# A graph network kernel whose first tile is rebuilt: loads in order of need, products as parts come, first inputs contiguous

## The chip, the cores and the metric

One core of a Trainium2 chip runs the kernel. The metric is the device time of one launch in microseconds (us), the median of several runs.

## What is computed

Two branches of a graph network share one 4096 x 4096 adjacency matrix, `adj`. One branch starts from `h = relu(layernorm(x))`, the other from `x2`; both have 4096 nodes with 128 features. All values are 32-bit floats.

```
h = maximum(layernorm(x), 0)
def branch(x, a, eps, W, b):
    ax = a @ x
    h = ax + (1.0 + eps[0]) * ax
    for i in range(3):
        h = relu(h @ W[i].T + b[i])
    return h
merged = concatenate((branch(h, adj, eps1, W1, b1), branch(x2, adj, eps2, W2, b2)), axis=1)
return x + merged @ Wm.T + bm
```

Nearly all arithmetic is the two products with `adj`, 4096 x 4096 x 128 each.

## The kernel before, in words

The host cuts `adj` into 8 groups of 512 result rows and each group into 8 tiles. A tile is 128 partitions x 2048 values (1 MB): 4 node blocks (`KB_TILE`), each 512 columns wide. A result of one group and one branch is 128 x 512 and is summed in one PSUM bank over 8 tiles.

To keep accuracy, every 32-bit operand is split into a high part in TensorE's rounded 32-bit type (`fp32r`) and a low part, which is the rest. ScalarE makes the high part by a copy, VectorE makes the low part by subtracting it. Three products stand for one: high tile with high features, high tile with low features, low tile with high features. So a tile costs 12 matmuls of 128x512 for `x2` and 12 for `h`, 24 in all.

The first two groups are worked off together (`first_aggregate`, `ORDER`), since the features still have to be prepared: steps s = 0 to 15, of which the first six take tiles 0, 1, 2 of group 0 and 1 in turn. "Tile s" below means step s. Tiles 0, 1 and 2 come in pieces (`PIECES`: four of 512 columns, two and two of 1024), each with its own load and its own splits; only the last piece of a tile counts up `adj_hi_done` and `adj_lo_done`, the others count up `early_hi_done` and `early_lo_done`. From tile 3 on a tile is one load, one high copy and one low subtraction.

The features come in chunks of 4 node blocks (128 x 512). For a chunk of `x2` ScalarE makes the high part (`split_x2`, L252) and VectorE the low part. For a chunk of `x` VectorE takes the statistics and moments (L440, L447, L450), ScalarE the root (`root_of_variance`, L256), VectorE from it the reciprocal deviation and the shift (`deviations`, L456 to L468, five small instructions), then ScalarE normalizes block by block (`normalize`, L261, four instructions) and copies the high part (`split_h`, L275), and VectorE subtracts (L473).

What orders the work is the order in which each engine's instructions are written; each engine works strictly in that order and waits on semaphores. At the start:

- SP's queue loads x2's chunk 0, pieces 1, 2 and 3 of tile 0, then tile 1's two pieces, chunk 1 of x and x2, tile 2's pieces, and so on.
- ScalarE's own queue loads x's chunk 0 and then piece 0 of tile 0.
- ScalarE: high part of x2's chunk 0, of piece 0, the root, high parts of pieces 1 and 2, `normalize(0)`, `split_h(0)`, high part of piece 3, then tile 1.
- VectorE: statistics, low part of x2, moments, low part of piece 0, `deviations(0)`, low parts of pieces 1 and 2, `split_h(0)`, low part of piece 3, then tile 1.
- TensorE: `WARM` = 10 matmuls on zeros in bf16 (`fill`, into a bank that is not read), then for tile 0 piece by piece: two matmuls per block on the high tile, one on the low tile, a `fill`; after the four pieces the 12 matmuls of `h`.

In DRAM, `x` and `x2` are 128 rows (one per partition) of 16 KB, of which a chunk takes 2 KB each; a tile has 128 rows of 8 KB, of which a piece of tile 0 takes 2 KB each. The ring of tiles in SBUF has 4 slots: tile s is loaded once VectorE is through with tile s - 4.

Of the kernel before, what the change touches and what calls it, by code (L numbers as in the profile page):

```python
# [25 lines left out]
STAGE = 4  # L26
LAYERS = 3
LN_EPS = 1e-5
WARM = 10
X2, H = 0, 1  # L30


def gnn_kernel(nc, adj_tiles, x, x2, x_t, weights_t, biases, eps, out_t):
    GROUPS, TILES = adj_tiles.shape[0], adj_tiles.shape[1]
    KBS = TILES * KB_TILE
    TILE_COLS = KB_TILE * ROWS
# [8 lines left out]
             + [(1, t) for t in range(PAIRED, TILES)])  # L45
    SECOND = TILES + PAIRED
    BATCH_COLS = 2 * KB_TILE
    assert x.shape == (P, KBS * P) and GROUPS * ROWS == x_t.shape[1] and TILES % RING == 0

    with ExitStack() as ctx:  # L50
        def sb(name, shape, dt=F32):
# [5 lines left out]
        def sem(name):  # L57
            return ctx.enter_context(nc.semaphore(name))
# [72 lines left out]
        std_step = sem("std_step")  # L131
        shift_done = sem("shift_done")
        norm_done = sem("norm_done")
        w_hi_done = sem("w_hi_done")
        w_lo_done = sem("w_lo_done")
        scale_done = sem("scale_done")
# [40 lines left out]
        def pieces(s):  # L177

            n = PIECES.get(s, 1)
            return [(p * KB_TILE // n, KB_TILE // n, EARLY.index((s, p)) if p < n - 1 else None) for p in range(n)]  # L180

        def load_piece(queue, s, k, n, early):
            g, t = ORDER[s]
            cols = slice(k * ROWS, (k + n) * ROWS)
            queue.dma_start(adj_raw[:, s % RING, cols], adj_tiles[g, t, :, cols]).then_inc(
                adj_landed[s % RING] if early is None else early_landed[early], 16)

        block = ctx.enter_context(nc.Block())
# [2 lines left out]
        @block.sync  # L191
        def _(sp):
            def load_tile(g, t):

                sp.wait_ge(adj_lo_done, g * TILES + (t - RING + 1))
                sp.dma_start(adj_raw[:, t % RING, :], adj_tiles[g, t]).then_inc(adj_landed[t % RING], 16)

            def load_x2(c):
                if c >= STAGE:
                    sp.wait_ge(x2_hi_done, c - STAGE + 1)  # L200
                    sp.wait_ge(x2_lo_done, c - STAGE + 1)
                sp.dma_start(x2_raw[:, c % STAGE, :], x2[:, c * CHUNK:(c + 1) * CHUNK]).then_inc(x2_landed[c % STAGE], 16)

            def load_x(c):
                if c >= STAGE:
                    sp.wait_ge(norm_done, c - STAGE + 1)
                sp.dma_start(x_raw[:, c % STAGE, :], x[:, c * CHUNK:(c + 1) * CHUNK]).then_inc(x_landed[c % STAGE], 16)

            load_x2(0)
            for piece in pieces(0)[1:]:  # L210
                load_piece(sp, 0, *piece)
            for s in range(1, 2 * TILES):
                if s >= RING:
                    sp.wait_ge(adj_lo_done, s - RING + 1)
                for piece in pieces(s):
                    load_piece(sp, s, *piece)
                for c in {1: (1,), 2: (2, 3), 4: (4, 5), 7: (6, 7)}.get(s, ()):
                    load_x(c)
                if s < TILES:
                    load_x2(s)  # L220
                if s == TILES:
                    sp.dma_start(eps_sb[:, :], eps.to_broadcast([P, 2])).then_inc(small_landed, 16)
                    sp.dma_start(bias[:, :], biases).then_inc(small_landed, 16)
                    sp.dma_start(w_raw[:, :], weights_t).then_inc(w_landed, 16)
            with sp.Fori(2, GROUPS) as g:
                for t in range(TILES):
                    load_tile(g, t)
            sp.wait_ge(y_done, GROUPS)
            sp.dma_start(out_t[:, (GROUPS - 1) * ROWS:(GROUPS - 1) * ROWS + HALVES[0].stop],
                         y_sb[:, HALVES[0]]).then_inc(res_in_y_out, 16)  # L230
# [3 lines left out]
        def _(act):  # L234
# [6 lines left out]
            def split_piece(s, k, n, early):  # L241
                if early is None:
                    act.wait_ge(adj_landed[s % RING], 16 * uses(0, s))
                else:
                    act.wait_ge(early_landed[early], 16)
                if s >= RING:
                    act.wait_ge(tile_used, s - RING + 1)
                cols = slice(k * ROWS, (k + n) * ROWS)
                act.activation(adj_hi[:, s % RING, cols], adj_raw[:, s % RING, cols], ACT.Copy).then_inc(  # L249
                    adj_hi_done if early is None else early_hi_done, 1)  # L250
# [5 lines left out]
            def root_of_variance(n):  # L256
                act.wait_ge(variance_done, n + 1)
                cols = slice(0, batch_cols(n))
                act.activation(root[:, cols], variance[:, cols], ACT.Sqrt).then_inc(root_done, 1)

            def normalize(c):  # L261

                n = batch_of(c)
                first = KB_TILE * BATCHES[n].index(c)
                act.wait_ge(shift_done, n + 1)
                if c >= 2:
                    act.wait_ge(h_lo_done, c - 1)
                for k in range(KB_TILE):
                    cols = slice(k * P, (k + 1) * P)
                    col = slice(first + k, first + k + 1)  # L270
                    last = act.activation(h_full[:, c % 2, cols], x_raw[:, c % STAGE, cols], ACT.Relu,
                                          scale=rstd[:, n % 2, col], bias=shift[:, n % 2, col])
                last.then_inc(norm_done, 1)

            def split_h(c):  # L275
                act.wait_ge(norm_done, c + 1)
                act.activation(chunk(feat_hi, H, c), h_full[:, c % 2, :], ACT.Copy).then_inc(h_hi_done, 1)
# [23 lines left out]
                act.dma_start(out_t[:, rows(g)], y_sb[:, :]).then_inc(res_in_y_out, 16)  # L301


            act.dma_start(x_raw[:, 0, :], x[:, 0:CHUNK]).then_inc(x_landed[0], 16)  # L304
            load_piece(act, 0, *pieces(0)[0])
            act.wait_ge(act_scratch_set, 1)
            act.activation(act_scratch[:, 0:1], act_scratch[:, 1:2], ACT.Sqrt)
            split_x2(0)
            split_piece(0, *pieces(0)[0])
            root_of_variance(0)  # L310
            split_piece(0, *pieces(0)[1])
            split_piece(0, *pieces(0)[2])
            normalize(0)
            split_h(0)
            split_piece(0, *pieces(0)[3])
            split_piece(1, *pieces(1)[0])
            split_piece(1, *pieces(1)[1])
            split_x2(1)
# [76 lines left out]
        def _(dve):  # L395
# [75 lines left out]
            def split_h(c):  # L471
                dve.wait_ge(h_hi_done, c + 1)
                dve.tensor_tensor(chunk(feat_lo, H, c), h_full[:, c % 2, :], chunk(feat_hi, H, c),  # L473
                                  ALU.subtract).then_inc(h_lo_done, 1)
# [7 lines left out]
            deviations(0)  # L482
            split_piece(0, *pieces(0)[1])
            split_piece(0, *pieces(0)[2])
            split_h(0)
            split_piece(0, *pieces(0)[3])
            split_piece(1, *pieces(1)[0])
            split_piece(1, *pieces(1)[1])
            statistics(1)
# [78 lines left out]
        def _(pe):  # L568
# [12 lines left out]
            def fill():  # L581
                pe.matmul(merge_ps[:, :], warm[:, 0:P], warm[:, :], start=True, stop=True)  # L582

            def first_aggregate(s):

                g, t = ORDER[s]
                banks, slot = (first_acc, acc)[g], s % RING
                if g == 0:
                    pe.wait_ge(x2_hi_done, t + 1)
                    pe.wait_ge(x2_lo_done, t + 1)  # L590
                for k, n, early in pieces(s):
                    pe.wait_ge(*((adj_hi_done, s + 1) if early is None else (early_hi_done, early + 1)))
                    add_blocks(X2, t, k, n, False, banks, slot)
                    pe.wait_ge(*((adj_lo_done, s + 1) if early is None else (early_lo_done, early + 1)))
                    mm = add_blocks(X2, t, k, n, True, banks, slot)
                    if s == 0:
                        fill()
                if t == TILES - 1:
                    mm.then_inc(acc_x2_done, 1)
                if g == 0:  # L600
                    pe.wait_ge(h_hi_done, t + 1)
                    pe.wait_ge(h_lo_done, t + 1)
                add_blocks(H, t, 0, KB_TILE, False, banks, slot)
                add_blocks(H, t, 0, KB_TILE, True, banks, slot).then_inc(tile_used, 1)

            def aggregate(g, t):

# [33 lines left out]
            pe.wait_ge(warm_set, 1)  # L641
            for _ in range(WARM):
                fill()
            for s in range(2 * TILES):
                first_aggregate(s)
                if s == SECOND + 1:
                    pe.wait_ge(w_lo_done, 1)
                if SECOND + 1 <= s < SECOND + 1 + LAYERS:
                    layer(0, s - SECOND - 1)
                if s == SECOND + 1 + LAYERS:  # L650
                    merge(0)
# [87 lines left out]
```

## Time and profile before

| | |
|---|---|
| median of 3 runs | 412.87 us (412.34 to 413.25) |
| the profiled execution | 413.45 us |
| its span, first to last instruction | 411.6 us |
| TensorE matmuls busy | 403.0 us, 98% |
| VectorE busy | 241.1 us, 59% |
| ScalarE busy | 184.8 us, 45% |
| read from HBM | 73.93 MB, 185 GB/s over the span |

The profiled execution's own time is 1.85 us longer than its span; that part lies ahead of the first and behind the last instruction. Busy shares are averages over stages that differ; the start, where features are prepared and the first tiles come in, has to be read by itself.

### The profile page before, as it was taken

To read this page: it belongs to the slowest core of one execution; us is meant where nothing else is said; L and a number is where in the kernel's file an instruction comes from. 1 tells how busy PE (TensorE), PEld (TensorE's weight loads), DVE (VectorE), ACT (ScalarE), POOL (GpSimd) and SP (SyncE) were. 2 spreads that over 40 slices of the span, in tenths; PEclk is the share of its full clock that TensorE was granted. 3 is DMA by queue.
4 is the path that set the end of the run, shared out by engine and by line. 5 is a ranking of instruction groups with operands and counts; after the bars stand their busy time and mean duration, and the time that the engine had idled before them with its cause. 6 is when DMAs were issued, how large, how long until landed. Compare 5 with 4: busy or idle time off the path is not lost.

```text
span 411.6 us, 4670 instructions
## 1 busy us (share of the span) xinstructions
PE 403.0 (98%) x1747; PEld 327.8 (80%) x1747; DVE 241.1 (59%) x316; ACT 184.8 (45%) x188; POOL 0.2 (0%) x4
## 2 busy tenths in 40 slices
PE   5999999999999999999999999999999999999996
PEld 2788888888888888888888888888888888888884
DVE  3879973857746608575167554666366562846423
ACT  4769983445435324461425416234163441536112
POOL 0000000000000000000000000000000000000000
PEclk8799999999999999999999999999999999999999
DMA  8998777454455544447373482725725456340100
GB/s 262 412 346 291 277 264 268 168 189 154 161 199 204 195 162 166 193 151 255 102 261 146 115 293 64 292 102 199 260 94 212 148 198 214 119 191 0 51 2 26
DMA packets 15133, 76.20 MB, mean 185 GB/s; under 512 B 1936, under 2 KB 2192, under 8 KB 7312
## 3 DMA queue, kind: packets, MB, share of 16 engines
q1 hardware_dynamic: 12528, 71.44, 47.9%
q10 hardware_dynamic: 2592, 4.59, 3.5%
q8 instruction: 7, 0.11, 0.1%
q14 instruction: 6, 0.05, 0.0%
HBM read 73.93 MB, written 2.10 MB: 185 GB/s over the span
## 4 chain that ended last, share of the span: by engine, by line
PE 97%; DMA 2%; DVE 0%; ACT 0%; ACTq 0%; issue 0%; DVEq 0%
PE acc_x L576 37%; PE acc_h L576 37%; PE layer_ps L576 11%; PE layer_ps L627 8%; PE merge_ps L627 2%; DMA adj_raw<-adj_tiles 2%; PE layer_ps L682 1%; PE merge_ps L582 0%; DVE y_sb L562 0%; ACT adj_hi L249 0%; DVE act_full L557 0%; PE merge_ps L703 0%; PE acc_x L682 0%; PE spare_ps L687 0%; PE merge_ps L687 0%; ACTq L304 0%
## 5 line engine op out<-in xcount | busy, mean ns | idle before, releaser
L400 DVE TENSOR_TENSOR adj_lo<-adj_raw,adj_hi 128x2048 fp32r<-128x2048 f32 x48 | 109.4, 2289 | 60.9 <-ACT adj_hi L239 60.9
L239 ACT ACTIVATE adj_hi<-adj_raw 128x2048 fp32r<-128x2048 f32 x48 | 90.4, 1909 | 27.9 <-issue 25.5
L576 PE MATMUL acc_x<-adj_hi,feat_hi 128*128 128x512 f32 x224 | 87.5, 390 | 0.0
L576 PE MATMUL acc_x<-adj_hi,feat_lo 128*128 128x512 f32 x224 | 87.3, 390 | 0.0
L576 PE MATMUL acc_h<-adj_hi,feat_hi 128*128 128x512 f32 x224 | 87.2, 389 | 0.0
L576 PE MATMUL acc_h<-adj_hi,feat_lo 128*128 128x512 f32 x224 | 87.2, 389 | 0.0
L290 ACT ACTIVATE act_full<-layer_ps,bias 128x512 f32<-128x512 f32 x42 | 28.9, 689 | 101.6 <-PE layer_ps L627 101.4
L576 PE MATMUL acc_h<-adj_lo,feat_hi 128*128 128x512 f32 x224 | 60.1, 390 | 0.0
L576 PE MATMUL acc_x<-adj_lo,feat_hi 128*128 128x512 f32 x224 | 60.0, 389 | 0.0
L407 DVE CAST act_hi<-act_full 128x512 fp32r<-128x512 f32 x56 | 23.7, 424 | 54.9 <-ACT act_full L290 54.9
L576 PEld LDWEIGHTS acc_x<-adj_hi,feat_hi 128*128 128x128 f32 x224 | 42.0, 188 | 9.2
L576 PEld LDWEIGHTS acc_x<-adj_hi,feat_lo 128*128 128x128 f32 x224 | 42.1, 188 | 9.1
L576 PEld LDWEIGHTS acc_h<-adj_hi,feat_hi 128*128 128x128 f32 x224 | 42.1, 188 | 8.8
L576 PEld LDWEIGHTS acc_h<-adj_hi,feat_lo 128*128 128x128 f32 x224 | 42.0, 188 | 8.7
L576 PEld LDWEIGHTS acc_h<-adj_lo,feat_hi 128*128 128x128 f32 x224 | 42.0, 188 | 8.7
L576 PEld LDWEIGHTS acc_x<-adj_lo,feat_hi 128*128 128x128 f32 x224 | 42.0, 188 | 8.7
L427 DVE TENSOR_TENSOR adj_lo<-adj_raw,adj_hi 128x2048 fp32r<-128x2048 f32 (+2 forms) x21 | 37.1, 1780 | 12.6 <-ACT adj_hi L249 12.6
L409 DVE TENSOR_TENSOR act_lo<-act_full,act_hi 128x512 fp32r<-128x512 f32 x56 | 38.8, 693 | 1.9
L249 ACT ACTIVATE adj_hi<-adj_raw 128x2048 fp32r<-128x2048 f32 (+2 forms) x21 | 30.9, 1495 | 4.3 <-DMA adj_raw<-adj_tiles 2.7
L576 PE MATMUL layer_ps<-adj_hi,feat_hi 128*128 128x512 f32 x64 | 27.3, 426 | 3.4 <-ACT adj_hi L249 3.4
L576 PE MATMUL layer_ps<-adj_hi,feat_lo 128*128 128x512 f32 x64 | 25.8, 403 | 0.0
L285 ACT ACTIVATE act_full<-acc_x,agg_scale 128x512 f32<-128x512 f32 x6 | 4.1, 690 | 46.2 <-PE acc_x L576 46.2
(68 smaller groups left out, 249.3 us busy)
## 6 DMA issues: line engine op xcount, KB each, us to landing
adj_raw<-adj_tiles SPq DMA_DIRECT2D x61, 1024.0 KB, 4.8
x_raw<-x SPq DMA_DIRECT2D x15, 256.0 KB, 6.8
adj_raw<-adj_tiles SPq DMA_DIRECT2D x4, 512.0 KB, 8.8
x_res<-x_t ACTq DMA_DIRECT2D x8, 256.0 KB, 3.5
y_t<-y_sb ACTq DMA_DIRECT2D x7, 256.0 KB, 2.7
adj_raw<-adj_tiles SPq DMA_DIRECT2D x3, 256.0 KB, 6.7
w_raw<-weights_t SPq DMA_DIRECT2D x1, 512.0 KB, 7.2
x_raw<-x ACTq DMA_DIRECT2D x1, 256.0 KB, 3.9
```

Source lines behind the costliest of these rows:

```text
L239: act.activation(adj_hi[:, t % RING, :], adj_raw[:, t % RING, :], ACT.Copy).then_inc(adj_hi_done, 1)
L249: act.activation(adj_hi[:, s % RING, cols], adj_raw[:, s % RING, cols], ACT.Copy).then_inc(adj_hi_done if early is None else early_hi_done, 1)
L285: act.activation(act_full[:, b, :], banks[b][:, :], ACT.Copy, scale=agg_scale[:, b:b + 1]).then_inc(act_full_done, 1)
L290: act.activation(act_full[:, b, :], layer_ps[i % 2][b][:, :], ACT.Relu, bias=layer_bias(i, b)).then_inc(act_full_done, 1)
L400: dve.tensor_tensor(adj_lo[:, t % RING, :], adj_raw[:, t % RING, :], adj_hi[:, t % RING, :], ALU.subtract).then_inc(adj_lo_done, 1)
L407: dve.tensor_copy(act_hi[:, b, :], act_full[:, b, :]).then_inc(act_hi_done, 1)
L409: dve.tensor_tensor(act_lo[:, b, :], act_full[:, b, :], act_hi[:, b, :], ALU.subtract).then_inc(act_lo_done, 1)
L427: dve.tensor_tensor(adj_lo[:, s % RING, cols], adj_raw[:, s % RING, cols], adj_hi[:, s % RING, cols], ALU.subtract).then_inc(adj_lo_done i ...
L576: mm = pe.matmul(banks[b][:, :], feat[:, b, kb * P:(kb + 1) * P], rows, start=(kb == 0 and not lo_tile and feat is feat_hi), stop=(kb == K ...
L627: mm = pe.matmul(out, w, a, start=(n == 0), stop=(n == len(parts) - 1))
L682: pe.matmul(tail_layer_ps[i % 2][half], mat(w_raw, layer_mat(i, H)), act_full[:, H, cols], start=True, stop=True).then_inc(tail_h_layer_do ...
```

## The change

Five things are edited.

1. Layout in DRAM: `x` and `x2` are handed over as 8 chunks, each 128 x 512 values contiguous; the first tile is handed over a second time (`adj_first`) as 4 pieces, each 128 x 512 contiguous. The other tiles stay.
2. Loads: all four pieces of tile 0 are issued on SP's queue, in order, behind x2's chunk 0. ScalarE's queue loads x's chunk 0 only.
3. ScalarE's order: high parts of pieces 0, 1 and 2, then the root, then the high part of piece 3, then `normalize` for two blocks, the high part of these two (`split_first_h(0)`), `normalize` for the other two, their high part.
4. VectorE's order: low part of piece 3 ahead of h's low part instead of behind it.
5. TensorE: `WARM` is 13 instead of 10, and a function of its own, `first_tile`, issues the 24 matmuls of tile 0 in another order, with a wait for each part just before its use, and with two fills instead of four.

```
-WARM = 10
+WARM = 13
...
-            queue.dma_start(adj_raw[:, s % RING, cols], adj_tiles[g, t, :, cols]).then_inc(
+            queue.dma_start(adj_raw[:, s % RING, cols], adj_first[k] if s == 0 else adj_tiles[g, t, :, cols]).then_inc(
...
-                sp.dma_start(x2_raw[:, c % STAGE, :], x2[:, c * CHUNK:(c + 1) * CHUNK]).then_inc(x2_landed[c % STAGE], 16)
+                sp.dma_start(x2_raw[:, c % STAGE, :], x2[c]).then_inc(x2_landed[c % STAGE], 16)
...
-                sp.dma_start(x_raw[:, c % STAGE, :], x[:, c * CHUNK:(c + 1) * CHUNK]).then_inc(x_landed[c % STAGE], 16)
+                sp.dma_start(x_raw[:, c % STAGE, :], x[c]).then_inc(x_landed[c % STAGE], 16)
...
-            for piece in pieces(0)[1:]:
+            for piece in pieces(0):
                 load_piece(sp, 0, *piece)
...
-            def normalize(c):
+            def normalize(c, nodes=range(KB_TILE)):
...
-                for k in range(KB_TILE):
+                for k in nodes:
...
-                last.then_inc(norm_done, 1)
+                last.then_inc(norm_done if KB_TILE - 1 in nodes else half_norm_done, 1)
+
+            def split_first_h(half):
+                act.wait_ge(*((half_norm_done, 1) if half == 0 else (norm_done, 1)))
+                cols = slice(half * CHUNK // 2, (half + 1) * CHUNK // 2)
+                act.activation(feat_hi[:, H, cols], h_full[:, 0, cols], ACT.Copy).then_inc(
+                    half_h_hi_done if half == 0 else h_hi_done, 1)
...
-            act.dma_start(x_raw[:, 0, :], x[:, 0:CHUNK]).then_inc(x_landed[0], 16)
-            load_piece(act, 0, *pieces(0)[0])
+            act.dma_start(x_raw[:, 0, :], x[0]).then_inc(x_landed[0], 16)
...
             split_x2(0)
             split_piece(0, *pieces(0)[0])
-            root_of_variance(0)
             split_piece(0, *pieces(0)[1])
             split_piece(0, *pieces(0)[2])
-            normalize(0)
-            split_h(0)
+            root_of_variance(0)
             split_piece(0, *pieces(0)[3])
+            normalize(0, range(KB_TILE // 2))
+            split_first_h(0)
+            normalize(0, range(KB_TILE // 2, KB_TILE))
+            split_first_h(1)
             split_piece(1, *pieces(1)[0])
...
             split_piece(0, *pieces(0)[2])
+            split_piece(0, *pieces(0)[3])
             split_h(0)
-            split_piece(0, *pieces(0)[3])
...
-                    if s == 0:
-                        fill()
...
+            def first_tile():
+
+                def add(b, feat, adj, nodes):
+                    for kb in nodes:
+                        mm = pe.matmul(first_acc[b][:, :], feat[:, b, kb * P:(kb + 1) * P],
+                                       adj[:, 0, kb * ROWS:(kb + 1) * ROWS],
+                                       start=(kb == 0 and feat is feat_hi and adj is adj_hi), stop=False)
+                    return mm
+
+                pe.wait_ge(x2_hi_done, 1)
+                pe.wait_ge(early_hi_done, 1)
+                add(X2, feat_hi, adj_hi, (0,))
+                fill()
+                pe.wait_ge(early_hi_done, 2)
+                add(X2, feat_hi, adj_hi, (1,))
+                pe.wait_ge(x2_lo_done, 1)
+                add(X2, feat_lo, adj_hi, (0, 1))
+                pe.wait_ge(early_hi_done, 3)
+                add(X2, feat_hi, adj_hi, (2,))
+                add(X2, feat_lo, adj_hi, (2,))
+                pe.wait_ge(early_lo_done, 1)
+                add(X2, feat_hi, adj_lo, (0,))
+                fill()
+                pe.wait_ge(adj_hi_done, 1)
+                add(X2, feat_hi, adj_hi, (3,))
+                add(X2, feat_lo, adj_hi, (3,))
+                pe.wait_ge(early_lo_done, 2)
+                add(X2, feat_hi, adj_lo, (1,))
+                pe.wait_ge(half_h_hi_done, 1)
+                add(H, feat_hi, adj_hi, (0, 1))
+                add(H, feat_hi, adj_lo, (0, 1))
+                pe.wait_ge(early_lo_done, 3)
+                add(X2, feat_hi, adj_lo, (2,))
+                pe.wait_ge(adj_lo_done, 1)
+                add(X2, feat_hi, adj_lo, (3,))
+                pe.wait_ge(h_hi_done, 1)
+                add(H, feat_hi, adj_hi, (2, 3))
+                add(H, feat_hi, adj_lo, (2, 3))
+                pe.wait_ge(h_lo_done, 1)
+                add(H, feat_lo, adj_hi, range(KB_TILE)).then_inc(tile_used, 1)
...
-            for s in range(2 * TILES):
+            first_tile()
+            for s in range(1, 2 * TILES):
                 first_aggregate(s)
...
-        "x": np.ascontiguousarray(x).reshape(P, -1),
-        "x2": np.ascontiguousarray(x2).reshape(P, -1),
+        "adj_first": np.ascontiguousarray(adj_tiles[0, 0].reshape(P, KB_TILE, ROWS).transpose(1, 0, 2)),
+        "x": np.ascontiguousarray(x.reshape(P, tiles, KB_TILE * d).transpose(1, 0, 2)),
+        "x2": np.ascontiguousarray(x2.reshape(P, tiles, KB_TILE * d).transpose(1, 0, 2)),
```

## Rows read from the trace of the kernel before

**Rows 1.** Page, busy time of each engine.
```profile
PE 403.0 (98%) x1747; PEld 327.8 (80%) x1747; DVE 241.1 (59%) x316; ACT 184.8 (45%) x188; POOL 0.2 (0%) x4
```

**Rows 2.** Chain of waits, 0 to 30 us: start, duration, what.
```profile
1.20 6.54 DMA adj_raw<-adj_tiles
...
8.54 1.62 PE layer_ps L576 x3
...
18.10 2.72 PE acc_x L576 x12
```

**Rows 3.** Stretches: length, busy time by engine (instructions), PEclk, DMA share, GB/s.
```profile
5.20:8.54 3.34, 0.00 (x1) 0.04 (x1) 1.50 (x9) 0.78 (x3) 0.00 (x0) 0.90 1.02 361
8.54:14.30 5.76, 5.76 (x14) 3.51 (x15) 4.27 (x11) 5.21 (x10) 0.00 (x0) 0.50 1.03 411
...
28.60:52.00 23.40, 23.40 (x105) 19.30 (x104) 22.59 (x59) 21.91 (x36) 0.00 (x0) 1.00 0.80 281
```

**Rows 4.** Timeline of TensorE's weight loads at tile 4: start, duration, instruction.
```profile
35.62 0.19 PEld L576 LDWEIGHTS layer_ps<-adj_hi,feat_lo 128*128 128x128 f32 x1
35.96 0.77 PEld L576 LDWEIGHTS layer_ps<-adj_lo,feat_hi 128*128 128x128 f32 x4
```

**Rows 5.** Timeline of VectorE, 0 to 64 us.
```profile
9.03 0.17 DVE L456 RECIPROCAL root_inv<-root 128x4 f32<-128x4 f32 x1
...
9.84 0.16 DVE L468 SCALAR_TENSOR_TENSOR shift<-mean_var,rstd 128x4 f32<-128x4 f32 x1
...
13.85 2.36 DVE L427 TENSOR_TENSOR adj_lo<-adj_raw,adj_hi 128x1024 fp32r<-128x1024 f32 x2 [0.18 <-ACT adj_hi L249]
...
33.62 2.28 DVE L427 TENSOR_TENSOR adj_lo<-adj_raw,adj_hi 128x2048 fp32r<-128x2048 f32 x1
```

**Rows 6.** Timeline of SP's queue: issues of pieces 2 and 3.
```profile
1.67 0.42 SPq L185 DMA_DIRECT2D adj_raw<-adj_tiles  x1
...
2.13 0.43 SPq L185 DMA_DIRECT2D adj_raw<-adj_tiles  x1
```

**Rows 7.** DMA issues in order of issue: x, pieces 1, 2, 3, tile 1; KB, us to landing.
```profile
x_raw<-x ACTq DMA_DIRECT2D x1, 256.0 KB, 3.9
...
adj_raw<-adj_tiles SPq DMA_DIRECT2D x1, 256.0 KB, 6.2
...
adj_raw<-adj_tiles SPq DMA_DIRECT2D x1, 256.0 KB, 6.7
...
adj_raw<-adj_tiles SPq DMA_DIRECT2D x1, 256.0 KB, 6.9
...
adj_raw<-adj_tiles SPq DMA_DIRECT2D x1, 512.0 KB, 7.7
```

**Rows 8.** Stretches of the first loads.
```profile
3.75:5.25 1.50, 1.37 (x5) 0.40 (x3) 0.59 (x3) 0.63 (x1) 0.00 (x0) 1.00 0.83 154
...
6.75:12.00 5.25, 3.46 (x9) 2.13 (x9) 2.65 (x8) 3.69 (x9) 0.00 (x0) 0.60 1.04 408
```

**Rows 9.** Timeline of ScalarE, 0 to 64 us.
```profile
7.76 0.63 ACT L249 ACTIVATE adj_hi<-adj_raw 128x512 fp32r<-128x512 f32 x1 [2.68 <-DMA adj_raw<-adj_tiles]
8.30 0.19 ACT L259 ACTIVATE root<-variance 128x4 f32<-128x4 f32 x1
...
10.04 1.65 ACT L271 ACTIVATE act_full<-x_raw,shift,rstd 128x128 f32<-128x128 f32 x4 [0.51 <-DVE shift L468]
11.72 0.63 ACT L277 ACTIVATE feat_hi<-act_full 128x512 fp32r<-128x512 f32 x1
...
17.63 1.05 ACT L249 ACTIVATE adj_hi<-adj_raw 128x1024 fp32r<-128x1024 f32 x1
```

**Rows 10.** Timeline of TensorE's matmuls.
```profile
1.23 3.89 PE L582 MATMUL merge_ps<-warm 128*128 128x512 bf16 x10 [1.23 <-DVE warm L477]
...
9.10 0.63 PE L576 MATMUL layer_ps<-adj_hi,feat_lo 128*128 128x512 f32 x1
9.53 0.63 PE L576 MATMUL layer_ps<-adj_lo,feat_hi 128*128 128x512 f32 x1
```

More of the change, by code:

```diff
@@ L28, with gnn_kernel @@
 LN_EPS = 1e-5
-WARM = 10
+WARM = 13
 X2, H = 0, 1
-def gnn_kernel(nc, adj_tiles, x, x2, x_t, weights_t, biases, eps, out_t):
+def gnn_kernel(nc, adj_tiles, adj_first, x, x2, x_t, weights_t, biases, eps, out_t):
     GROUPS, TILES = adj_tiles.shape[0], adj_tiles.shape[1]
@@ L47, in gnn_kernel @@
     BATCH_COLS = 2 * KB_TILE
-    assert x.shape == (P, KBS * P) and GROUPS * ROWS == x_t.shape[1] and TILES % RING == 0
+    assert x.shape == (TILES, P, CHUNK) and GROUPS * ROWS == x_t.shape[1] and TILES % RING == 0
     with ExitStack() as ctx:
@@ L133, in gnn_kernel @@
         norm_done = sem("norm_done")
+        half_norm_done = sem("half_norm_done")
+        half_h_hi_done = sem("half_h_hi_done")
         w_hi_done = sem("w_hi_done")
```

## The prediction, made before the result was known

> **What bounds the kernel now.** First the page: TensorE is busy for 403.0 of 411.6 us [rows 1]. No engine is worth speeding up over the whole span; only the start can give. The chain of waits, read in order of time, says how it starts: one transfer of the adjacency, issued at 1.20 us, takes 6.54 us, and from 8.54 us the chain is TensorE alone [rows 2]. The stretches agree: TensorE does nothing from about 5.2 to 8.54 us, and then is busy for the whole of each stretch (5.76 of 5.76, 23.40 of 23.40) [rows 3]. From 8.54 to 14.3 its granted clock is 0.50, the 1.2 GHz level. So it looks as if whatever starts the first tile earlier comes off the end.
>
> That is the trap. Matmuls are dense, so the next question is how late their inputs are, tile by tile. In the stretch 28.6 to 52.0 VectorE is busy for 22.59 of 23.40 us and ScalarE for 21.91 [rows 3]: both splitters have as little room as TensorE. The tightest place is tile 4's low part. VectorE starts it at 33.62 and takes 2.28, so it is there at 35.90. The weight loads there come every 0.22 to 0.23 us, and the one after 35.62 is due at 35.85; it starts at 35.96 [rows 4, 5]. TensorE thus waits some 0.1 us for VectorE there already (the page lists no wait, since the matmul before it covers nearly all). The spare time of that place is zero. (A matmul starts some 0.15 us after its input: the first copy is done at 7.76 + 0.63 = 8.39, the matmul starts at 8.54 [rows 2, 9].) So the gain is the smaller of two: how much earlier TensorE is through the first tile, and how much earlier the chain of ScalarE and VectorE, from tile 1's first low part (13.85 us) on, runs. From 13.85 to 35.90 that chain is made of work and of waits of the two engines for each other, so it shifts as a whole.
>
> **The loads.** Now x's first chunk lands at 0.75 + 3.9 = 4.65 us, x2's a little before; the four pieces of the first adjacency tile at 1.20 + 6.54 = 7.7 (piece 0, alone with x's chunk on ScalarE's queue) [rows 2] and on SP's at 1.2 + 6.2 = 7.4, 1.67 + 6.7 = 8.4 and 2.13 + 6.9 = 9.0 [rows 6, 7]. Pieces 0 to 2 take from 4.65 to 8.4, 1.25 us each. At 408 GB/s [rows 8] 262,144 bytes take 0.64, and piece 3 follows piece 2 by 0.7. The excess lies in one spell: from 3.75 to 5.25 the transfers are in flight for 83% of the time, but move only 154 GB/s [rows 8]. The change does three things here. Piece 0 goes from ScalarE's queue to the head of the pieces on SP's, so the four come in order of need instead of at once. Every later SP issue (tile 1's pieces, x, x2) comes one issue later, 0.43 us [rows 6]; tile 1's first piece, issued behind piece 3 at 2.6, lands at 2.6 + 7.7 = 10.3 now [rows 7] and is not wanted before 11.7 (below), so that costs nothing. And the chunks of x and x2 and the four pieces become 256 KB contiguous instead of 128 rows of 2 KB at steps of 16 and 8 KB.
>
> What decides is when piece 2 lands, since ScalarE now does its copy ahead of the root. Upper end: contiguity does nothing, the same bytes stand ahead of it, 8.4. Lower end: the slow spell is gone, three pieces at 0.7 behind x: 4.65 + 2.1 = 6.75. For the low end speaks that the spell falls on the first reads that step through a 1 MB tile, which is what contiguity removes; for the upper one that later pieces with the same step run at the full rate, so the step alone is not slow. Neither row is nearer; I take the middle, 7.5. On the order of landing the Trainium skill (DMA: Bandwidth & Descriptors, "Issuing engines are not separate DMA queues") says that transfers of all issuing engines share the same 16 DMA engines, so another queue saves only issue time. By that rule the move of piece 0 brings piece 2 not a bit earlier, and the sum would be by the upper end. The same page ("Latency and other measured facts") puts slow copies at large power-of-two row steps down to streams hitting the same memory channels, and advises contiguous tiles; its steps are far larger than these, and by it the sum would be by the lower end.
>
> **ScalarE and VectorE up to tile 1.** Let L be piece 2's landing. ScalarE: a 512-column copy lasts 0.63, the next instruction starts 0.54 after it, the root lasts 0.19 [rows 9]. Root done: L + 0.73. (Now it is done at 8.49, but VectorE is on piece 0's low part until it starts the deviations at 9.03.) VectorE needs 9.84 + 0.16 - 9.03 = 0.97 for them [rows 5], so the shift is there at L + 1.73. Piece 3's copy, which was behind the normalization, now runs in this gap. Normalization starts at L + 1.77. Four nodes last 1.65, one about 0.48 and so 0.39 from one to the next [rows 9]: two end at L + 2.64. The half copy is in no row; between the 0.19 of a tiny one and the 0.63 of 512 columns, and nearer the latter: 0.42 (a 1024-column copy is 1.05, 0.42 more for 512 columns [rows 9]). Its own wait and start cost 0.03 each. Then two more nodes, and the second half copy ends at L + 4.3; its bounds move this by up to 0.4. The split into halves costs 0.25 against the 2.31 from 10.04 to 12.35 now [rows 9]; taking piece 3's copy (0.54) off the path gives more. Tile 1's first copy starts at L + 4.2, is done at L + 5.3, and VectorE's low part starts then. VectorE's three low parts of pieces 1 to 3 (three times 0.6) and its share of h fit in between.
>
> So the chain's shift is 13.85 - (L + 5.3) = 8.55 - L. With L = 7.5 it is **1.05 us**; with the ends, 0.15 and 1.8.
>
> **TensorE's side.** Piece 0 lands at about 6.2 (two spacings ahead of piece 2, rounded), its copy is done at 6.85, and the first matmul starts at 7.0 instead of 8.54. The work is the same 24 matmuls; fills go from four to two in the tile, and three come ahead of it, where they end by 6.4 even at 0.43 each (ten end at 1.23 + 3.89 = 5.1 [rows 10]). At 0.43 us apiece at the 1.2 GHz level (9.10 to 9.53) and 0.23 at the 2.4 GHz one (12 in 2.72) [rows 2, 10], with the clock coming back at 14.3 as now [rows 3], 17 are issued by 14.3 and nine follow in 2.1: 16.4, against 18.1 now [rows 2]. The gain on this side is 1.5 to 1.7 even with the clock at its lower level as long as now, and more if it is granted earlier. It isn't the smaller one. The new order's waits (the second h half at L + 4.3 = 11.8) lie ahead of the time at which TensorE reaches them. Contiguous later chunks of x and x2 hide behind work.
>
> The sum: the profiled execution took 413.45 for a span of 411.6. Less 1.05 it is 412.4. The median of the runs is 0.6 under the profiled one, so **411.8 us**, 0.25% less.
>
> **Rivals.**
> A, the loads land as before (L = 8.4 to 7.9): the slow spell stays. For it: the spell hits queue starts, strided or not. Gain 0.15 to 0.65, 412.5. TensorE would then start early and stall around tiles 3 and 4.
> B, the slow spell is gone (L near 6.75): gain 1.8, 411.1. For it: nothing slow is seen later. Against: the spell is there from the very first transfers on. TensorE's side would not bind: a start near 6.2, 19 issued by 14.3, seven more in 1.6, through at 15.9, which is 2.2 earlier.
> C, slower: one queue in flight instead of two. In the slow spell ScalarE's queue still moved its piece; alone on SP's queue piece 0 could take all the slow transfers and push piece 2, and with it the root, the shift and the chain, past 8.55. Each us after that costs one. With L = 9.5 it is 0.95 slower, 413.8; a loss of over 0.2% needs 9.4, later than even piece 3 lands now. Against it: total bytes ahead of piece 2 don't grow.
> D, the bound stays where TensorE is: if VectorE's chain were no limit, 1.6 and more, inside B.
>
> **Chances.** 0.2% of this kernel, 0.83 us, is about what its measurement can tell. Forecast (L 7.1 to 7.9, gain 0.65 to 1.45, its own range 411.4 to 412.2) 0.37; A 0.28; B with D 0.26; C 0.09, of which 0.05 beyond 0.2%. Faster: 0.26 and three quarters of 0.37, 0.54. Slower 0.05. Same 0.41. The range goes to near B's and A's ends, 410.7 to 412.9.
>
> **What would show it.** In the profile after: piece 2's landing near 7.5; root right behind its copy; the first matmul near 7.0; VectorE's low part of tile 1 near 12.8; waits of TensorE, some 0.5 us in sum, for high or low parts of tiles 2 to 4, where now there is only the 0.1. If TensorE shows no such wait, the limit I place on VectorE is wrong; if piece 2 lands outside 6.75 to 8.4, the loads are.

## The result, and the profile after

The kernel after takes **411.52 us** (median of 10 runs, 410.75 to 411.93), the kernel before 413.07 beside it (10 runs). The ratio is 0.9964, 95% interval 0.9956 to 0.9972: faster by 0.36%, 1.55 us. The forecast was 1.05 us less; the range held it. The profiled execution has a span of 409.8 us, 1.8 less than before. (Every experiment below has its own runs of the kernel before beside it, so small differences between experiments are also given by the ratios.)

The loads first. Landings of x's chunk, pieces 0 to 3 and tile 1's first piece (KB, us from issue to landing), which answer to [rows 7]:

```profile
x_raw<-x ACTq DMA_DIRECT2D x1, 256.0 KB, 3.4
...
adj_raw<-adj_first SPq DMA_DIRECT2D x1, 256.0 KB, 3.5
...
adj_raw<-adj_first SPq DMA_DIRECT2D x1, 256.0 KB, 4.1
...
adj_raw<-adj_first SPq DMA_DIRECT2D x1, 256.0 KB, 4.5
...
adj_raw<-adj_first SPq DMA_DIRECT2D x1, 256.0 KB, 4.7
...
adj_raw<-adj_tiles SPq DMA_DIRECT2D x1, 512.0 KB, 6.3
```

Issued at 1.19, 1.67, 2.13 and 2.61, the pieces land at 4.7, 5.8, 6.6 and 7.3; before they landed at 7.7, 7.4, 8.4 and 9.0. The stretches of the first loads answer to [rows 8]:

```profile
3.75:5.25 1.50, 1.50 (x5) 0.60 (x4) 1.06 (x5) 1.15 (x2) 0.00 (x0) 1.00 0.85 305
...
6.75:12.00 5.25, 4.99 (x21) 3.52 (x21) 3.35 (x10) 4.68 (x11) 0.00 (x0) 1.00 0.99 367
```

From 3.75 to 5.25 us the transfers move 305 GB/s instead of 154. The later stretch fell from 408 to 367: a slower spell, 279 GB/s from 6.75 to 8.25 us, now lies where tile 1's strided pieces begin; before, that stretch ran at 400.

ScalarE (start, duration), to be read beside [rows 9]. In order: piece 2's copy, the root, piece 3's copy, normalization and copy by halves, tile 1.

```profile
6.69 0.63 ACT L251 ACTIVATE adj_hi<-adj_raw 128x512 fp32r<-128x512 f32 x1 [0.27 <-DMA adj_raw<-adj_first]
7.23 0.19 ACT L261 ACTIVATE root<-variance 128x4 f32<-128x4 f32 x1
7.33 0.63 ACT L251 ACTIVATE adj_hi<-adj_raw 128x512 fp32r<-128x512 f32 x1
8.47 0.88 ACT L273 ACTIVATE act_full<-x_raw,shift,rstd 128x128 f32<-128x128 f32 x2 [0.50 <-DVE shift L477]
9.38 0.42 ACT L280 ACTIVATE feat_hi<-act_full 128x256 fp32r<-128x256 f32 x1
9.70 0.86 ACT L273 ACTIVATE act_full<-x_raw,shift,rstd 128x128 f32<-128x128 f32 x2
10.60 0.42 ACT L280 ACTIVATE feat_hi<-act_full 128x256 fp32r<-128x256 f32 x1
10.92 1.99 ACT L251 ACTIVATE adj_hi<-adj_raw 128x1024 fp32r<-128x1024 f32 x2
```

VectorE, beside [rows 5]:

```profile
7.45 0.18 DVE L465 RECIPROCAL root_inv<-root 128x4 f32<-128x4 f32 x1 [0.70 <-ACT root L261]
...
12.00 2.36 DVE L436 TENSOR_TENSOR adj_lo<-adj_raw,adj_hi 128x1024 fp32r<-128x1024 f32 x2 [0.26 <-ACT adj_hi L251]
...
31.75 2.28 DVE L436 TENSOR_TENSOR adj_lo<-adj_raw,adj_hi 128x2048 fp32r<-128x2048 f32 x1
```

Tile 1's low part starts at 12.00 instead of 13.85, tile 4's at 31.75 instead of 33.62: 1.85 and 1.87 us earlier. The distance between the two is 19.75 us, and was 19.77: the chain shifts as a whole. TensorE, beside [rows 10]:

```profile
1.23 5.45 PE L591 MATMUL merge_ps<-warm 128*128 128x512 bf16 x13 [1.23 <-DVE warm L486]
6.32 0.58 PE L617 MATMUL layer_ps<-adj_hi,feat_hi 128*128 128x512 f32 x1
...
13.16 0.39 PE L585 MATMUL acc_x<-adj_hi,feat_hi 128*128 128x512 f32 x1
...
20.46 0.50 PE L585 MATMUL layer_ps<-adj_hi,feat_hi 128*128 128x512 f32 x1 [0.34 <-ACT adj_hi L251]
...
26.06 0.50 PE L585 MATMUL acc_x<-adj_hi,feat_hi 128*128 128x512 f32 x1 [0.89 <-ACT adj_hi L251]
...
28.39 1.19 PE L585 MATMUL acc_x<-adj_lo,feat_hi 128*128 128x512 f32 x4 [0.22 <-DVE adj_lo L436]
```

TensorE is on tile 1 at 13.16 instead of near 18 (17.94 in the timeline before). Tile 5 starts here, before and after:

```profile
39.72 0.39 PE L576 MATMUL acc_x<-adj_hi,feat_hi 128*128 128x512 f32 x1
...
37.85 0.39 PE L585 MATMUL acc_x<-adj_hi,feat_hi 128*128 128x512 f32 x1
```

So nearly 5 us are won up to tile 1, and 1.9 are left at tile 5: TensorE gives back 2.9 of them at tiles 2, 3 and 4, in waits for ScalarE and VectorE that the kernel before, but for its 0.1 us, didn't have. (The waits in brackets, 1.45 us, understate it: a matmul's end is modelled and covers part of each, and the short ones aren't listed.) TensorE's clock, columns as in [rows 3]:

```profile
8.54:14.30 5.76, 5.50 (x24) 4.08 (x24) 4.69 (x7) 4.83 (x9) 0.00 (x0) 1.00 1.03 410
14.30:18.10 3.80, 3.80 (x18) 3.18 (x17) 3.63 (x17) 2.12 (x5) 0.00 (x0) 1.00 1.05 415
18.10:28.60 10.50, 8.98 (x36) 6.18 (x36) 7.80 (x27) 6.84 (x12) 0.00 (x0) 1.00 1.03 409
```

From 8.54 to 14.30 us the granted clock is 1.00 where it was 0.50. Before, TensorE idled for 3.4 us between the fills and the first tile and the lower level followed; here no wait is listed there. It isn't the three more fills alone: layout_only below has the old ten, a wait of 0.76 us, and also 1.00.

### The profile page after: what moved, and what is told of

It reads as the page before. It is cut to its first block, busy times and chain, and to the rows that moved or that the text cites. A ratio compares the mean times of both kernels' runs of the same rounds, so it can differ in the third digit from the quotient of the medians.

```text
span 409.8 us, 4672 instructions
## 1 busy us (share of the span) xinstructions
PE 402.8 (98%) x1748; PEld 326.3 (80%) x1748; DVE 241.0 (59%) x316; ACT 185.3 (45%) x189; POOL 0.2 (0%) x4
## 4 chain that ended last, share of the span: by engine, by line
PE 92%; DVE 3%; ACT 2%; DMA 1%; SPq 0%; issue 0%; DVEq 0%
PE acc_h L585 37%; PE acc_x L585 36%; PE layer_ps L585 8%; PE layer_ps L675 8%; PE merge_ps L675 2%; DVE adj_lo L436 1%; DMA adj_raw<-adj_first 1%; ACT adj_hi L251 1%; ACT act_full L273 1%; DVE stats L449 1%; PE layer_ps L731 1%; DVE y_sb L571 0%; SPq L187 0%; DVE mean_var L456 0%; ACT feat_hi L280 0%
## 5 line engine op out<-in xcount | busy, mean ns | idle before, releaser
L585 PE MATMUL layer_ps<-adj_hi,feat_hi 128*128 128x512 f32 x56 | 21.9, 391 | 0.3 <-ACT adj_hi L251 0.3
L585 PE MATMUL layer_ps<-adj_hi,feat_lo 128*128 128x512 f32 x56 | 21.8, 389 | 0.0
```

What stands on the lines that cost most here:

```text
L585: mm = pe.matmul(banks[b][:, :], feat[:, b, kb * P:(kb + 1) * P], rows, start=(kb == 0 and not lo_tile and feat is feat_hi), stop=(kb == K ...
```

## The experiments

Three theories. **Theory 1:** the chain of ScalarE and VectorE sets the end, and it follows the landing of the pieces, which contiguity moves. **Theory 2:** the new order gives the gain. **Theory 3:** TensorE's own path through the first tile sets it. "T1 low" is the start of VectorE's low part of tile 1, "T4 low" that of tile 4, both from each kernel's profile; before, 13.85 and 33.62.

| kernel | median us | ratio to before (95%) | T1 low | T4 low |
|---|---|---|---|---|
| after | 411.52 | 0.9964 (0.9956 to 0.9972) | 12.00 | 31.75 |
| order_only | 413.62 | 1.0009 (0.9999 to 1.0018) | 14.29 | 34.05 |
| layout_only | 411.35 | 0.9958 (0.9941 to 0.9974) | 11.76 | 31.52 |
| adj_contig | 412.04 | 0.9971 (0.9960 to 0.9983) | 12.36 | 32.12 |
| x_contig | 412.23 | 0.9985 (0.9975 to 0.9994) | 12.97 | 32.73 |
| fills8 | 411.75 | 0.9958 (0.9944 to 0.9972) | 12.27 | 32.02 |
| delay_dve | 412.30 | 0.9978 (0.9968 to 0.9988) | 11.85 | 32.19 |
| root_early | 411.22 | 0.9949 (0.9933 to 0.9966) | 11.62 | 31.39 |
| stats_only | 410.20 | 0.9925 (0.9908 to 0.9941) | 12.01 | 30.23 |
| best | 408.97 | 0.9892 (0.9876 to 0.9909) | 11.39 | 29.61 |
| best_half | 409.54 | 0.9903 (0.9886 to 0.9919) | 11.65 | 29.88 |
| p0_act | 411.14 | 0.9947 (0.9930 to 0.9964) | 11.98 | 31.75 |
| spread | 412.42 | 0.9987 (0.9976 to 0.9999) | 13.52 | 33.29 |

**order_only: the new order with the old layout.**

```
-            queue.dma_start(adj_raw[:, s % RING, cols], adj_first[k] if s == 0 else adj_tiles[g, t, :, cols]).then_inc(
+            queue.dma_start(adj_raw[:, s % RING, cols], adj_tiles[g, t, :, cols]).then_inc(
...
-                sp.dma_start(x2_raw[:, c % STAGE, :], x2[c]).then_inc(x2_landed[c % STAGE], 16)
+                sp.dma_start(x2_raw[:, c % STAGE, :], x2[:, c * CHUNK:(c + 1) * CHUNK]).then_inc(x2_landed[c % STAGE], 16)
...
```

The same for x, and the arrays are handed over as before.

> The kernel after, but x, x2 and the first tile lie in memory as before (strided). Theory 1 (the chain of ScalarE and VectorE sets the end, and it follows the landing of piece 2, which contiguity brought from 8.4 to 6.6 us): piece 2 lands at 8.0 to 8.4, VectorE's low part of tile 1 starts 5.3 later at 13.3 to 13.7, gain 0.15 to 0.55 us, some 412.7. Theory 2 (the order of loads and products gives the gain, contiguity nothing): 411.5 as the kernel after. Theory 3 (TensorE's own start sets the end): it starts some 1 us earlier than before, gain 1 us or more.

Measured: no gain, a median 0.4 us above before with an interval that just holds 1. ScalarE's timeline says why:

```profile
6.46 0.63 ACT L251 ACTIVATE adj_hi<-adj_raw 128x512 fp32r<-128x512 f32 x1 [0.26 <-DMA adj_raw<-adj_tiles]
8.98 0.63 ACT L251 ACTIVATE adj_hi<-adj_raw 128x512 fp32r<-128x512 f32 x1 [1.89 <-DMA adj_raw<-adj_tiles]
9.52 0.19 ACT L261 ACTIVATE root<-variance 128x4 f32<-128x4 f32 x1
```

ScalarE waits 1.89 us for piece 2, with the root, whose input is there since 6.2, behind it in the same order. Piece 2 lands at 8.9, later than the 8.0 to 8.4 that I gave it, and the 14.29 of the table is 5.4 behind it. Theory 2 falls, and theory 3 too: TensorE's first matmul is at 6.39 instead of 8.54 and its clock is at 1.00 from 8.54 to 14.30, for nothing.

**layout_only: the old order with the new layout.** The kernel before, with `adj_first[k]`, `x[c]` and `x2[c]` alone.

> The kernel before with the contiguous arrays alone: its old order on every engine, piece 0 on ScalarE's queue, four fills in the tile, ten ahead. Theory 1: pieces land 1.5 us or more earlier; the root stands behind piece 0 alone, so with piece 0 at 5.4 the shift is there at 7.7, the copy of h at 10.0, and VectorE's low part of tile 1 starts at about 11.5 instead of 13.85: gain 1.8 to 2.3 us, 411.0, as fast as the kernel after or faster. Theory 2: no gain, 413.1.

Measured 411.35, in four runs: the whole gain, and T1 low 0.24 earlier than with the new order. Stretches of its first loads:

```profile
3.75:5.25 1.50, 1.50 (x5) 0.46 (x3) 0.85 (x5) 0.63 (x1) 0.00 (x0) 1.00 1.04 378
5.25:6.75 1.50, 0.74 (x3) 0.30 (x2) 1.47 (x8) 0.99 (x3) 0.00 (x0) 1.00 1.08 396
6.75:8.25 1.50, 1.50 (x6) 0.58 (x4) 1.36 (x7) 1.19 (x3) 0.00 (x0) 1.00 0.81 216
```

378 GB/s where it was 154, and a slow stretch of 216 later, when tile 1's strided pieces come.

**adj_contig and x_contig: one array each.** In the kernel after, x and x2 strided again, or the first tile strided again.

> The kernel after with x and x2 strided as before, the first tile's pieces contiguous. Theory 1: x lands at 4.6 instead of 4.15, piece 2 at about 7.1, gain 1.4 us, some 411.7. If the slow spell is the strided first read of whichever array, x's own spell (ahead of 3 us) returns and nothing else. Theory 2: 411.5.

> The kernel after with the first tile's pieces strided as before, x and x2 contiguous. Theory 1: the slow spell (154 GB/s from 3.75 to 5.25 us) comes back with piece 0, piece 2 lands at 7.6 to 8.0, gain 0.5 to 0.9 us, some 412.4. If the spell came from x and x2 instead, piece 2 lands at 6.6 and the time is 411.5.

adj_contig: 412.04, and from 3.75 to 5.25 us 374 GB/s. Piece 2 lands at 7.0, against 6.5 to 6.9 in the profiles with all contiguous (below). x_contig: 412.23, piece 2 at 7.6, and the slow stretch is back:

```profile
3.75:5.25 1.50, 1.50 (x8) 0.64 (x6) 1.03 (x5) 0.63 (x1) 0.00 (x0) 1.00 0.85 187
```

So the spell belongs to the strided tile. By the ratios the tile's layout is worth 1.6 us with x and x2 strided (order_only to adj_contig) and 0.9 with them contiguous (x_contig to the kernel after). That of x and x2 is worth 1.0 us with the tile strided (order_only to x_contig); with the tile contiguous it is 0.3, and the intervals overlap, so that it isn't shown. Why x and x2 matter at all stays open: x's first chunk lands at 4.2 in order_only and in x_contig.

**spread: each piece strided, in a region of its own.** Each piece's rows are padded to 8 KB, and the load takes `adj_first[k, :, 0:ROWS]`.

```
-        "adj_first": np.ascontiguousarray(adj_tiles[0, 0].reshape(P, KB_TILE, ROWS).transpose(1, 0, 2)),
+        "adj_first": np.ascontiguousarray(np.pad(adj_tiles[0, 0].reshape(P, KB_TILE, ROWS).transpose(1, 0, 2),
+                                                 ((0, 0), (0, 0), (0, 3 * ROWS)))),
```

> The kernel after, with the four pieces in DRAM each in a region of its own of 1 MB, 128 rows of 2 KB at steps of 8 KB (the rest is padding that isn't read). Tells what makes the slow spell. Theory S (every first pass of strided rows over fresh memory is slow, the pieces behind piece 0 were fast only because they read between rows just read): all four pieces are slow, the spell is longer than with the old layout, piece 2 lands at 8.4 or later, time 412.9 or more. Theory T (it strikes once, at the first strided load, whatever comes after): as with strided pieces in place, piece 2 lands at about 7.5, 412.2. Theory U (the memory is only slow at the start of a launch): 411.5.

Measured: 412.42, piece 2 at 8.2, between S and T and clearly not U. From 3.75 to 5.25 it is 187 GB/s, then 318 and 381: the later pieces, from memory as fresh as piece 0's, are not as slow as piece 0. Neither theory fits alone; what makes a strided transfer slow early in the launch stays open.

**p0_act: piece 0 back on ScalarE's queue.** Its load is moved; all else is the kernel after.

> The kernel after with piece 0 loaded on ScalarE's queue, behind x's chunk, as before the change. The root waits for the copy of piece 2, which stands at the same place of the bytes. Theory 1: piece 2 lands within 0.2 us of now, ScalarE takes its issue (0.45 us) ahead of the table load which hides it; no change, 411.5. Rival: two queues in flight share the engines unevenly, piece 0 lands about a us later, up to 0.5 us lost, 412.0.

Measured 411.14 in four runs, with an interval that overlaps that of the kernel after, and T1 low 11.98 against 12.00. The time doesn't change, but the landings do, and two shifts cancel. Piece 0, alone on its queue behind x, and the three copies behind it:

```profile
adj_raw<-adj_first ACTq DMA_DIRECT2D x1, 256.0 KB, 4.4
...
5.63 1.67 ACT L251 ACTIVATE adj_hi<-adj_raw 128x512 fp32r<-128x512 f32 x3 [1.00 <-DMA adj_raw<-adj_first]
```

Issued at 1.2, it lands at 5.6 instead of 4.7, as the rival had it. Piece 2, issued 0.46 us earlier, lands at 6.3 instead of 6.6. ScalarE now waits for piece 0 and then copies the three without a gap, so the root comes at 7.20 as it did at 7.23. The Trainium skill (DMA: Bandwidth & Descriptors, "Issuing engines are not separate DMA queues") says that all issuing engines' transfers share the same 16 DMA engines and that another queue saves only issue time. On piece 2 and on the time the run agrees; which piece lands first did change with the queue.

**fills8: more work for TensorE alone.**

```
+                for _ in range(8):
+                    fill()
                 pe.wait_ge(h_lo_done, 1)
```

> The kernel after with eight more fills (matmuls of 0.23 us whose result isn't read) in the first tile, ahead of the last four products: 1.8 us more work for TensorE and nothing else. Theory 1 (the chain of ScalarE and VectorE sets the end): TensorE's waits behind the first tile, 2.3 us in sum, shrink by 1.8 us, the time stays at 411.5 within 0.2. Theory 3 (TensorE's own path sets the end): 1.8 us more, 413.3.

Measured 411.75, 0.2 above the kernel after (by the ratios 0.2 below), with intervals that overlap. In its list of TensorE's waits those at tiles 2 and 3 are gone but for 0.2 us (the lines with L617 are in the first tile):

```profile
PE layer_ps L617 <- ACT adj_hi L251: 0.7, 1, 0.7
PE layer_ps L617 <- ACT feat_hi L280: 0.3, 1, 0.3
PE acc_x L585 <- DVE adj_lo L436: 0.2, 1, 0.2
```

1.8 us of work went into waits. Theory 3 falls.

**delay_dve: more work for VectorE alone.** Ahead of `deviations(1)`:

```
+            dve.tensor_tensor(pad[:, :], x2_raw[:, 1, :], chunk(feat_hi, X2, 1), ALU.subtract)
```

> The kernel after with one more VectorE subtraction of 128x512 (0.60 us, into a tile that nothing reads) ahead of the deviations of chunk 1. Theory 1: everything from there to tile 4 comes 0.6 us later and so does the end, 412.1. Theory 3: VectorE's work lies beside TensorE's, no change, 411.5.

Measured 412.30, 0.8 over the kernel after (0.6 by the ratios) for 0.60 expected; each of its nine runs is slower than each of the ten of the kernel after. In the profile, tile 1's and tile 4's low parts:

```profile
11.85 2.36 DVE L437 TENSOR_TENSOR adj_lo<-adj_raw,adj_hi 128x1024 fp32r<-128x1024 f32 x2 [0.26 <-ACT adj_hi L252]
...
32.19 2.29 DVE L437 TENSOR_TENSOR adj_lo<-adj_raw,adj_hi 128x2048 fp32r<-128x2048 f32 x1
```

That is 20.34 us instead of 19.75: 0.59 us late, all of it. The two runs together, 1.8 us for nothing on one engine and 0.6 us in full on the other, show which one sets the end.

**root_early, stats_only and best: shortening the chain.** The root goes ahead of piece 2's copy; VectorE's statistics fill its wait for ScalarE (stats_only); best has both, and h's first chunk whole.

```
             split_piece(0, *pieces(0)[1])
+            root_of_variance(0)
             split_piece(0, *pieces(0)[2])
-            root_of_variance(0)
...
             split_piece(2, *pieces(2)[0])
+            statistics(2)
             split_h(1)
             split_piece(2, *pieces(2)[1])
-            statistics(2)
             moments(2)
```

> The kernel after with ScalarE's root moved ahead of the copy of piece 2 (behind that of piece 1). VectorE waits 0.70 us for the root now. Theory 1: the deviations start at about 6.7 instead of 7.45, VectorE's low part of tile 1 at 11.3 instead of 12.0, and the end comes 0.7 us earlier, 410.8. Theory 3: ScalarE's copy of piece 2 comes 0.1 us later, no gain or a small loss.

> The kernel after with one edit, VectorE's statistics of chunks 2 and 3 ahead of the low part of h's chunk 1, where it waits 1.25 us for ScalarE. Theory 1: the chain to tiles 3 and 4 gets 1.2 us shorter; the waits of 1.6 us that TensorE has at tiles 3 and 4 go, those at tile 2 (0.7 us) stay: gain 1.2 us, 410.3.

> A version meant to beat both: the kernel after with the root ahead of piece 2's copy, chunk 0 of h normalized and copied whole as before (0.25 us less on ScalarE), and VectorE's statistics of chunks 2 and 3 (1.64 us) moved ahead of the low part of h's chunk 1, where VectorE waits 1.25 us for ScalarE. Theory 1: 0.7 + 0.2 us at the first tile and up to 1.2 us at the statistics, 2 us earlier than the kernel after, 409.5; if tile 2's low part becomes the late one, only 1 us, 410.5. Theory 3: no gain over the kernel after.

root_early gave 0.3 of the 0.7, with intervals that overlap: T1 low comes 0.38 earlier. In its profile pieces 1 and 2 land 0.5 and 0.3 us later than in that of the kernel after, and what normalization waits for last is no longer the shift but the copies of pieces 2 and 3. In best_half (below) piece 1 is early and piece 2 as late as here: the shift comes 0.4 us earlier than in root_early, but normalization at 8.13 against 8.10. Whether the 0.7 is there with equal landings is not shown. stats_only gave 1.3 us, 1.2 expected; T1 to T4 low is 18.22 us. best gave 2.55 over the kernel after, **408.97 us**, 1.1% less than before. Its chain of what ended last is TensorE from 10.46 us on (start, duration):

```profile
10.46 3.47 PE layer_ps L615 x14
13.92 2.72 PE acc_x L583 x12
16.64 2.72 PE acc_h L583 x12
19.36 5.44 PE layer_ps L583 x24
```

**best_half: best, with h's first chunk by halves.** In `best`, `normalize(0)` and `split_h(0)` are replaced by the four calls of the kernel after.

> The best version so far (root early, h whole, statistics moved; 408.97) but with the first chunk of h in halves as in the kernel after. TensorE is the bound there and waits 0.9 us for h's first high part (ready at 10.40, the half at 9.4), while ScalarE and VectorE have next to no room left. Theory 1: TensorE's wait goes, but the chain gets 0.25 us longer and is again the late one: 409.2. Rival (TensorE alone is the bound now): 408.2.

Measured 409.54 against 408.97, intervals overlapping: no gain, T1 low 0.26 later, which is the price that the halves were given. The rival (TensorE alone bounds best) falls: with the halves TensorE's first matmul of h starts at 9.50 instead of 10.46, and nothing came of it. The two sides are nearly level there.

## Why the prediction was right in direction and short in size

**The bound: right.** That TensorE's dense matmuls hide a chain of the two splitters without spare time at tile 4 was read from one weight load 0.1 us late [rows 4]. The waits after, fills8 and delay_dve show it. So do all fourteen profiles together: whatever was edited, the last store is issued 374.79 to 374.84 us after T4 low.

**The sum 8.55 - L: right.** With the landing of piece 2 at 2.13 + 4.5 = 6.63 it gives 1.92; measured 1.85. Step by step: root done at L + 0.79 (0.73 forecast), normalization at L + 1.84 (1.77), second half copy done at L + 4.39 (4.3), low part at L + 5.37 (5.3). The half copy, in no row before, took the 0.42 that was estimated. In the eight kernels in which the root stands behind piece 2 and ScalarE isn't held by piece 0 (the kernel after, order_only, adj_contig, x_contig, fills8, delay_dve, stats_only, spread), L goes from 6.53 to 8.93 and T1 low follows it by 5.3 to 5.4.

**The landing: the term that was mis-sized.** I took L = 7.5, the middle of 6.75 and 8.4; it is 6.63, beyond the lower end. That is rival B, given 0.26. The time, 411.52, is inside the forecast's own 411.4 to 412.2, but only since the forecast started from the 412.87 of three runs; the kernel before measured 413.07 beside it. The gain of 1.55 is beyond the forecast's 1.45, and the landing is rival B's. Both ends were wrong by a bit. The lower one held x's landing fixed at 4.65 and gave each piece 0.7; x landed at 0.74 + 3.4 = 4.14 and the three pieces took 0.83 each on average. (Contiguity is not shown to be what brought x earlier: strided, it lands at 4.2 in order_only and 4.4 in adj_contig.) The upper one took the order of bytes for the order of time: with the old layout and the new order piece 2 lands at 8.9, so order_only gains nothing where rival A had 0.15 at least.

**What the order is worth: not seen.** The prediction worked the sum for both edits at once and never asked what layout alone would do under the old order. By the same rows it would have been some 2 us: there the root stands behind piece 0. layout_only took 411.35. With the arrays contiguous, all the edits of order together gave nothing that the runs can tell.

**TensorE's side: far off, without harm.** Through the first tile at 13.2, not 16.4. I let its clock come back at 14.3 as before; it never went down (granted 1.00), as the idle stretch ahead of the tile was gone. The fills even delay it: piece 0's copy is done at 5.36, the last fills are still 0.43 us apart, and the first matmul starts at 6.32. None of it reaches the end. The waits were put at 0.5 us in sum at tiles 2 to 4; they come to 2.9 us by the lead that TensorE loses, since it gets there so much earlier.

**Rival C** (the root late behind piece 2) lost here, but order_only shows its outcome: piece 2 lands past 8.55 and the chain is 0.4 late. Its reason, one queue in flight instead of two, is not shown: no run has strided pieces on two queues under the new order.

The median moved by 1.55 us, the profiled span by 1.8. Landings differ by some tenths of a us between executions: in the seven profiles with the same loads (the kernel after, fills8, delay_dve, root_early, stats_only, best, best_half) piece 2 lands at 6.5 to 6.9. The last store differs too: 2.8 to 3.1 us from issue to landing in thirteen profiles, 2.0 in that of x_contig, whose profiled execution is 0.8 us shorter than its T4 low would make it. So one profile's shift isn't the median's to better than that.

## What to carry to other kernels

A busy engine without gaps may still be held by another: compare, tile by tile, when an input is ready and when it is used, and look for the one place without spare time before giving a faster start a price. When an edit has a layout part and an order part, work out the sum for each alone. In an in-order engine, don't put an instruction whose input is ready (the root) behind one that waits for a transfer: in order_only that wait was 1.89 us.

## What the runs showed of the hardware

While the first tile's 256 KB pieces came as 128 rows of 2 KB at 8 KB steps, the transfers moved 154 to 216 GB/s between 3.75 and 5.25 us, in four kernels (before, order_only, x_contig, spread); with contiguous pieces 259 to 378, in the ten others. In those ten the slow stretch came later: 216 to 279 GB/s from 6.75 to 8.25 us, where tile 1's strided pieces begin, against 328 to 400 in the four. Later loads with the same steps ran near 410 GB/s. So the slowness goes with the first strided reads of the adjacency and does not last; the runs don't explain it, and a step that isn't a power of two was not tried.

The Trainium skill (DMA: Bandwidth & Descriptors, "Latency and other measured facts") tells of slow copies at row steps that are large powers of two, 512 KiB and more, and advises to lay tiles out contiguously. The runs agree with the advice for steps of 8 KB, early in the launch.
